# Values products of attention in blocks of two steps, with the probabilities of all eight key tiles kept

### Which function is being tuned?

```python
x = x + attn(layernorm(x), wq, wk, wv)     # x: (2, 1024, 128)
# inside attn, q and k after rotary embedding:
scores = jnp.einsum('bqhd,bkhd->bhqk', q, k) / jnp.sqrt(8.)
attn = jax.nn.softmax(scores, axis=-1)
out = jnp.einsum('bhqk,bkhd->bqhd', attn, xv)
```

### Which lines change?

Two values products are issued together, after the second pair of steps: in step 2 those of steps 0 and 1, and in step 0 of the next unit those of steps 2 and 3. Steps 1 and 3 issue none. `probs` has room for all eight key tiles of a unit where it had four, and ScalarE's wait before it overwrites them is set to the values product four steps back.

```diff
-        probs = sb("probs", [P, 4, SEQ])
+        probs = sb("probs", [P, BT, SEQ])
...
-                            past(act, s_pv, 4 * n + i // 4 - 1)
-                        act.activation(probs[:, (i // 2) % 4, (i % 2) * HALF:(i % 2 + 1) * HALF], bank[4 + i % 2],
+                            past(act, s_pv, 4 * n + i // 4 - 3)
+                        act.activation(probs[:, i // 2, (i % 2) * HALF:(i % 2 + 1) * HALF], bank[4 + i % 2],
...
-                                        probs[:, (2 * k + e) % 4, h * HALF:(h + 1) * HALF],
+                                        probs[:, 2 * k + e, h * HALF:(h + 1) * HALF],
...
                         scores(n, j, 4 * k)
                         scores(n, j, 4 * k + 1)
-                        if k > 0:
-                            values_product(n, j % 2, k - 1, 2 * g + j // 2)
-                        elif where > 0 or j > 0:
+                        if k == 2:
+                            values_product(n, j % 2, 0, 2 * g + j // 2)
+                            values_product(n, j % 2, 1)
+                        elif k == 0 and (where > 0 or j > 0):
+                            values_product(n - 1, (j + 1) % 2, 2)
                             values_product(n - 1, (j + 1) % 2, 3)
                         scores(n, j, 4 * k + 2)
                         scores(n, j, 4 * k + 3)
...
             groups(pe, body)
+            values_product(UNITS - 1, 1, 2)
             values_product(UNITS - 1, 1, 3)
             out_transpose(PAIRS - 1, UNITS)
```

### What did one profiled run look like?

One profiled execution on the slowest core, in us unless ns is written; L12 is line 12 of the kernel. 1 busy time (PEld: TensorE's weight loads), 2 busy tenths in 40 slices (PEclk: granted clock), 3 DMA queues, 4 the chain that ended last, 5 costly groups with the idle time before them and its releaser, 6 DMA issues.

```text
span 905.2 us, 13763 instructions
## 1 busy us (share of the span) xinstructions
PE 723.8 (80%) x4299; PEld 349.2 (39%) x4299; DVE 586.7 (65%) x1082; ACT 427.4 (47%) x816; POOL 231.2 (26%) x386
## 2 busy tenths in 40 slices
PE   4749990599999999999998598894567789589891
PEld 2402220132333223333322146673214679446671
DVE  5667771377877778777785379233486877689331
ACT  1614770377777777677776442111474542132110
POOL 3820110011101111011111006144413456315252
PEclk9857996699999999999999999997688989899996
DMA  3230169110101111110100001302000000001303
GB/s 108 70 110 18 46 109 76 34 51 26 44 21 39 37 38 33 33 36 26 50 15 24 0 2 56 90 30 68 1 1 0 1 1 2 1 4 57 92 30 109
DMA packets 47539, 35.93 MB, mean 40 GB/s; under 512 B 11452, under 2 KB 38632, under 8 KB 47496
## 3 DMA queue, kind: packets, MB, share of 16 engines
q1 hardware_dynamic: 43064, 29.92, 13.4%
q0 software_dynamic: 2368, 4.41, 1.5%
q10 hardware_dynamic: 2064, 1.05, 0.4%
HBM read 22.17 MB, written 13.01 MB: 39 GB/s over the span
## 4 chain that ended last, share of the span: by engine, by line
PE 37%; DVE 22%; issue 16%; POOL 9%; SPq 6%; ACT 4%; DMA 4%; POOLq 1%; DVEq 0%; ACTq 0%
PE obank L1326 10%; PE ebank L1313 8%; PE mbank L1299 7%; POOL y_dram L626 4%; DVE before L846 4%; DVE xbc L959 4%; DVE negmax L737 4%; DVE before L844 2%; ACT probs L1097 2%; DVE stats L689 1%; PE mbank L1465 1%; DVE xn L700 1%; PE mbank L1545 1%; SPq L424 1%; SPq L420 1%
## 5 line engine op out<-in xcount | busy, mean ns | idle before, releaser
L737 DVE TENSOR_REDUCE negmax<-mbank 128x1 f32<-128x1024 f32 x256 | 302.0, 1217 | 125.0 <-PE mbank L1299 121.7
L1097 ACT ACTIVATE probs<-ebank 128x512 f32<-128x512 f32 x512 | 279.5, 595 | 154.9 <-PE ebank L1313 154.8
L1313 PE MATMUL ebank<-qa,ka 99*128 99x512 bf16 x512 | 163.1, 390 | 39.6 <-DMA qa<-maxrows 30.2
L1299 PE MATMUL mbank<-ka,qa 96*128 96x512 bf16 x512 | 141.7, 398 | 18.3 <-DMA ka<-kparts_dram 13.0
L1326 PE MATMUL obank<-probs,vstage 128*32 128x512 f32 x1024 | 138.1, 611 | 7.8 <-POOL vstage L595 6.3
L1313 PEld LDWEIGHTS ebank<-qa,ka 99*128 99x128 bf16 x512 | 41.8, 97 | 195.4 <-ACT probs L1097 147.6
L1299 PEld LDWEIGHTS mbank<-ka,qa 96*128 96x128 bf16 x512 | 48.3, 99 | 85.5 <-DVE negmax L737 21.6
L564 POOL TENSOR_TENSOR maxparts<-negmax,zeros 128x8 bf16<-128x8 f32 x32 | 6.4, 200 | 273.9 <-DVE negmax L737 273.9
L615 POOL DMA_INDIRECT sorted_dram<-xn,slot x32 | 40.3, 1260 | 67.8 <-DVE slot L831 60.4
L626 POOL DMA_INDIRECT y_dram<-y_sb,dest x42 | 39.4, 939 | 62.5 <-DVE y_sb L908 53.3
L1122 ACT ACTIVATE hidden<-mbank,b1T 128x320 f32<-128x320 f32 x28 | 14.8, 528 | 76.5 <-PE mbank L1465 76.5
(11 more groups left out here) (223 smaller groups left out, 957.7 us busy)
## 6 DMA issues: line engine op xcount, KB each, us to landing
qa<-qparts_dram SPq DMA_DIRECT2D x96, 48.0 KB
ka<-kparts_dram SPq DMA_DIRECT2D x32, 144.0 KB
w<-in_L_ffn_W_dram SPq DMA_DIRECT2D x16, 256.0 KB, 2.6
sorted_dram<-zeros SPq DMA_DIRECT2D x2, 1120.0 KB, 18.5
y_dram<-y_sb SPq DMA_DIRECT2D x8, 256.0 KB, 2.6
gathered<-y_dram SPq DMA_DIRECT2D x8, 256.0 KB, 3.7
sorted_x<-sorted_dram SPq DMA_DIRECT2D x14, 129.0 KB, 2.3
qparts_dram<-parts SPq DMA_DIRECT2D x6, 256.0 KB, 3.1
```

The source lines that it names most:

```text
L737: dve.tensor_reduce(negmax[:, j % 2, i:i + 1], mbank[:, i % 2, :], AX.X, ALU.max, negate=True).then_inc(s_mx, 1)
L1097: act.activation(probs[:, (i // 2) % 4, (i % 2) * HALF:(i % 2 + 1) * HALF], bank[4 + i % 2], ACT.Exp, scale=ATT_SCALE).then_inc(s_pr, 1)
L1299: ins = pe.matmul(bank[2 * (i % 2) + h], qa[0:KROWS, slot, i * P:(i + 1) * P], ka[0:KROWS, slot, h * HALF:(h + 1) * HALF], start=True, sto ...
L1313: pe.matmul(bank[4 + i % 2], ka[0:KROWS + PARTS, slot, (i // 2) * P:(i // 2 + 1) * P], qa[0:KROWS + PARTS, slot, (i % 2) * HALF:(i % 2 + 1 ...
```

### How fast was the old version?

| | |
|---|---|
| time, median of 3 runs (lowest to highest) | 901.51 us (898.5 to 903.32) |
| span of the profiled execution | 905.2 us |
| TensorE matmuls (PE) busy | 723.8 us, 80% |
| VectorE (DVE) busy | 586.7 us, 65% |
| ScalarE (ACT) busy | 427.4 us, 47% |
| GpSimd (POOL) busy | 231.2 us, 26% |
| row maxima on VectorE (`negmax`), 256 | 302.0 us |
| exponentials on ScalarE (`probs`), 512 | 279.5 us |
| scores matmuls (`ebank`), 512 | 163.1 us |
| maxima matmuls (`mbank`), 512 | 141.7 us |
| values matmuls (`obank`), 1024 records | 138.1 us |

### Did it help?

Run time went up by 3.6%.

The changed kernel takes 935.36 us (median of 4 runs, 933.98 to 937.35) against 902.41 us before (4 runs, 898.5 to 904.38): 1.0364 times the time, 95% interval 1.0333 to 1.0396, or 33 us more. The two profiled executions differ by less, 27.0 us (spans 905.2 and 932.2), because the one of before was a long execution of its kernel and the one of after a short one: listed times lie 1.8 us above their spans, so 905.2 stands for some 907 us, above all four times of before, and 932.2 belongs to the 933.98 us run.

The account below looks back on a forecast made before the run. Attention's ring of engines was taken as the bound, with exponentials uncovered in steps without values products. A unit of about 13.2 us against 12.54, some 0.65 us on 30 units, adds 19 us: 920 us, 8 in 10 between 907 and 932.

Parts of the forecast that it names:

- That the time would rise: Attention: ScalarE, with two exponentials (1.08 us) under the doubled block, starves for most of 1 us; slower, chance 0.83.
- That the block itself gains at most 0.15 us in two steps: TensorE in attention: one transition into and out of the values products goes in two steps, at most 0.15 us.
- The cycle of two steps: Attention, from the scores after one doubled block to the next block's end: 6.25 to 6.4 us, against 5.76 before.
- a unit of 13.2: One attention unit: 12.5 to 12.8 us plus some 0.6, about 13.2, against 12.54 before.
- the maxima behind the row done at 3.95 us: Step without values products: last two scores wait until about 2.85 us, then maxima end near 3.95, counted after the block.
- The extra 0.6 us for transposes and copy: Each attention unit: some 0.6 us for transposes and the output copy, which falls into an uncovered stretch.
- The last two units: Attention's units: some 0.65 us more on 30 of the 32, 19 us; the other two got no size.
- The strongest way to the other side: Unit starts save 0.88 us, block's second half needs no transition, exponentials catch up: unit 12.2 us, kernel 891; faster, chance 0.10.

### Why was the prediction right in its direction and too low in its size?

**The main cause.** In a step without values products four scores products stand in a row on TensorE, and there are two banks for them. The third can start only when ScalarE has emptied the first, and nothing else is in the order for TensorE to do. After the change these four hold TensorE 1.78 us, before it the two pairs of a step held it 1.02 us, and that 0.76 us is more than the whole 0.69 us that two steps grew by (from 5.76 to 6.45). With one values product in every step again, lateness and buffer as in the change and the output copy moved behind the products it needs, the kernel took 893.01 us instead of 935.36; with the copy alone moved it took 936.83. No run kept the joined block, two values products in one, and put other work into the row, so it is the ledger of the trace, and not a run, that puts the loss in the row and not in the block. The Trainium skill, Perfetto Trace Analysis, section Matmuls, advises to rotate independent matmuls through different banks of PSUM, the memory of TensorE's results, so that the emptying of one overlaps the next. The trace agrees where other work stood between the pairs of scores products (0.44 and 0.58 us a pair); with four of them in a row on two banks the third waits 0.42 us for an exponential.

**That the time would rise: right, and by the mechanism named.** The prediction said that the joined block leaves ScalarE with only two exponentials and the step after it leaves the exponentials uncovered. On the page ScalarE's wait for scores products grew by 29.6 us (154.8 to 184.4) and TensorE's time without matmuls from 3.73 to 9.53 us in eight units.

**That the block itself gains at most 0.15 us in two steps: right.** Two values products in one block took 1.86 us, two single ones 2 x 1.00, which is 0.14 us less.

**The cycle of two steps: the step that failed.** A cycle runs from the scores products behind one joined block to those behind the next, here without a transpose or an output copy. The prediction had 6.25 to 6.4 us for it and went on with a unit of 13.2, which is two cycles of 6.3 and 0.6 for transposes and copy. It measured 6.45. Through the row of four scores products the forecast held; it had the maxima behind the row done at 3.95 us after the joined block, and they were done at 4.06, because the second pair of these maxima products waits 0.29 us for VectorE, which starves under the joined block as ScalarE does (idle 1.59 us there, 0.53 in a step before the change) and is then behind. The prediction followed the exponentials alone and left VectorE's ring of two maxima banks out. With row maxima over half of the columns, and nothing else changed, these maxima took 0.87 us instead of 0.97, and the cycle 6.34, inside the forecast. The scores pair ahead of the joined block took 0.53 us, and 0.44 was forecast.

**So a unit grew by 0.93 us and not by 0.65.** The extra 0.6 us for transposes and copy was right (13.47 less 2 x 6.45 is 0.57), but the unit took 13.47 us, above the 13.4 to which the prediction's own terms add up. Over the 24 and a half units between the stop for loads and the last two this alone is 23 us, where the forecast had 16 for them and 19 for 30 units.

**The last two units: a term without a size of its own.** They have no maxima products for units ahead. They went from 26.14 to 31.08 us, 4.9 more, where the prediction had at most 1.3 (it counted 30 of the 32 units at 0.65 and did not say which two were left out). Window rows of the changed kernel (length, busy times, granted clock):

```profile
510.15:541.23 31.08, 26.31 (x123) 6.28 (x121) 4.68 (x13) 18.73 (x35) 3.61 (x9) 0.84 0.03 9
```

and of the kernel before:

```profile
485.27:511.41 26.14, 20.55 (x115) 4.79 (x113) 4.68 (x13) 18.56 (x35) 3.58 (x9) 1.00 0.04 11
```

The granted clock is 0.84 after and 1.00 before. Three of the five blocks of values products there took 3.46, 2.70 and 3.09 us (from their starts to the next product's), where a block took 1.86 at the full clock: 3.7 us of the 4.9. The prediction had no term for the clock.

**The strongest way to the other side,** that the waits saved at the starts of units outweigh the uncovered exponentials, did not come. The waits for staged values did go, but they were worth less than the 0.88 us allowed for them, which was read off the start of a unit that also holds an output copy: in eight units before the change TensorE waited 2.2 us for staged values and 1.5 us for exponentials behind the output copy, 0.46 us a unit together. With one values product a step, late as in the change, and the copy moved, both waits are gone and the kernel took 893.01 us, 0.9883 times that of before (interval 0.9856 to 0.9911).

The two traces account for 27.0 us: 1.1 in the first units, 23.8 in the next 24 and a half, 4.9 in the last two, and 2.8 fewer afterwards. The medians differ by 33 us. The other 6 us are the distance of the two profiled executions from the medians of their kernels, and were not divided further.

### What carries over to other kernels?

Blocks of work on the engine that feeds others are also the cover under which the others empty its banks. Before two of them are joined, count what stands between two uses of the same bank: here 0.42 us from the start of a scores product to the start of its exponential and 0.54 for the exponential, with two banks. Count this for every engine that empties banks: here VectorE was close behind ScalarE. If a product is late anyway, move it without joining it: moved by one step and left single, with the output copy moved behind it, the kernel took 0.9883 times the time before. How much of that is the copy's new place was not measured by itself.

### What did the runs show that was not expected?

The round trip through a scores bank has a part that shorter exponentials do not remove: with exponentials and row maxima over half of the columns the third of four scores products still came 0.86 us after the first (1.07 with full work), since the exponential starts 0.42 us after the start of its product.

Two limits stood one behind the other. Halving the exponentials gave 0.2 us a unit, halving the maxima 0.1, and both 1.08. With the exponentials halved the row of four scores products fell from 1.78 to 1.36 us and the maxima block behind it rose from 0.97 to 1.39, so a cycle stayed at 6.45 us.

The clock fell in the changed kernel three times in the last two units, the first time behind a wait of 2.23 us of TensorE for a bank of maxima. The timeline shows the wait and the block behind it:

```profile
509.71 0.61 PE L1299 MATMUL mbank<-ka,qa 96*128 96x512 bf16 x2 [2.23 <-DVE negmax L737]
...
510.15 0.63 PE L1313 MATMUL ebank<-qa,ka 99*128 99x512 bf16 x2
...
510.71 3.53 PE L1326 MATMUL obank<-probs,vstage 128*32 128x512 f32 x16
```

From 510.15 to 514.00 us the granted clock was 0.56, close to the lower of its levels of 1.2 and 2.4 GHz. It was 0.62 from 517.31 to 521.78 and 0.58 from 530.92 to 535.03, each time over a joined block, behind scores products with waits of 0.20 to 0.59 us and no longer one. At the start of these units the kernel before waited 2.00 us and kept its full clock through both, and so did the kernel with one late values product a step. So the long wait alone does not tell when the clock falls: with row maxima over half of the columns the wait there was 1.17 us, the first joined block ran at 1.00, and the second and the fourth at 0.62 and 0.59. With both halves left out it stayed at 1.00 in either order. What decides it was not tried.
